# A graph layer with a ternary feed-forward: the down product's scale on ScalarE, and GpSimd's mean columns written four pairs ahead

### What does this kernel compute?

```python
# x: (10000, 512) f32; src, dst: (10000,) int32, sorted by dst; 8 heads of 64; F = 64
def _bitlinear(x, w):
    w_scale = jnp.clip(jnp.mean(jnp.abs(w)), EPS, None)
    w_q = jnp.clip(jnp.round(w / w_scale), -1.0, 1.0) * w_scale
    x_scale = 127.0 / jnp.clip(jnp.max(jnp.abs(x), axis=-1, keepdims=True), EPS, None)
    x_q = jnp.clip(jnp.round(x * x_scale), -128.0, 127.0) / x_scale
    return jnp.einsum('bsi,oi->bso', x_q, w_q)   # value; the rest is for gradients

def _L0_ffn_ref(x, w_up, w_down):
    h = _bitlinear(x, w_up)
    h = jax.nn.relu(h)
    h = jnp.clip(jnp.round(h), -128.0, 127.0)
    return _bitlinear(h, w_down)

x = x + _L0_gnn_ref(_layernorm(x, axis=-1), edge_index, Ws, Wb, a_w, a_b)   # attention over edges
x = x + _L0_ffn_ref(_layernorm(x, axis=-1)[None], w_up, w_down)[0]
```

### What was edited?

VectorE no longer computes sdn = top[DOWN] x qsc; ScalarE does, in its step after the square root and ahead of the ReLU, and signals `sdn_ready`, which VectorE waits for ahead of the output tiles. VectorE's wait on its own last mark goes. GpSimd writes the mean columns of pairs 0 to 3 before it waits for the corrected row, and those of pair q + 4 behind the gathers of pair q, where it waits for the last readers of that column, eight pairs back; the gathers of pair q need only the mark of columns that were written four pairs ago.

```diff
--- before.py
+++ after.py
@@ -334,6 +334,7 @@
         std_ready = sem("std_ready")
         qs_ready = sem("qs_ready")
         sup_ready = sem("sup_ready")
+        sdn_ready = sem("sdn_ready")
         qm_ready = [sem(f"qm_ready{k}") for k in range(2)]
         qt_ready = sem("qt_ready")
         qt_copied = [sem(f"qt_copied{k}") for k in range(2)]
@@ -666,6 +667,17 @@
             gp.sem_inc(pool_gate, 1)
             gp.indirect_dma_start(fixrow[:], None, rows, bass.IndirectOffsetOnAxis(ap=fix_idx[:], axis=0),
                                   bounds_check=lim_rows, oob_is_err=False).then_inc(fix_got, 16)
+            def means(q):
+                a = q % YS
+                if q < YS:
+                    gp.wait_ge(x_got4[a], 16)
+                else:
+                    gp.wait_ge(y_ready, q - YS + 1)
+                    gp.wait_ge(sq_done, q - YS + 1)
+                return ch.mark(gp.tensor_scalar(y_pair(a)[:, :, D], meanT[:, 2 * q:2 * q + 2], -0.5, None, ALU.mult))
+
+            put = [means(q) for q in range(FS)]
+
             gp.wait_ge(fix_ready, 1)
             gp.sem_inc(pool_gate, 1)
             gp.indirect_dma_start(rows, bass.IndirectOffsetOnAxis(ap=fix_idx[:], axis=0), fixrow[:], None,
@@ -680,12 +692,14 @@
                 wait(gp, y_ready, q - FS + 1)
                 if q == NQ - 1:
                     gp.wait_ge(tail_in, 16)
-                ch.link(gp.tensor_scalar(y_pair(a)[:, :, D], meanT[:, 2 * q:2 * q + 2], -0.5, None, ALU.mult))
+                ch.need(put[q])
                 gp.sem_inc(pool_gate, 1)
                 for k in range(2):
                     where = last_sb[:, 2 * q + k:2 * q + k + 1] if q < NQ - 1 else last_end[:, k:k + 1]
                     gp.indirect_dma_start(y_pair(a)[:, k, :], None, rows, bass.IndirectOffsetOnAxis(ap=where, axis=0),
                                           compute_op=ALU.add, bounds_check=lim_rows, oob_is_err=False).then_inc(rg_got[q % FS], 16)
+                if q + FS < NQ:
+                    put.append(means(q + FS))
 
 
         @block.scalar
@@ -842,9 +856,11 @@
                 if on(q0):
                     act.wait_ge(sq_done, q0 + 1)
                     act.activation(top[:, (a0 + 1) % 2, STD, :], sqsum[:, a0, :], ACT.Sqrt, bias=epsT[:], scale=1.0 / D).then_inc(std_ready, 1)
+                if on(q2):
+                    act.wait_ge(h_ready, q2 + 1)
+                    act.activation(sdn[:, m % 2, :], top[:, m % 2, DOWN, :], ACT.Copy, scale=qsc[:, 1:2]).then_inc(sdn_ready, 1)
                 if on(q1):
                     act.wait_ge(sup_ready, q1 + 1)
-                    wait(act, h_ready, q1)
                     act.wait_ge(up_done, q1 + 1)
                     for k in range(2):
                         ins = act.activation(hid[:, k, 0:F], up_ps[:, k * F:(k + 1) * F], ACT.Relu, scale=sup[:, a1 % 2, k:k + 1])
@@ -1430,15 +1446,13 @@
                     return ve.scalar_tensor_tensor(o_tile(a3 % 2, k), dn_ps[a3 % 2][:, k, :], sdn[:, a3 % 2, k:k + 1],
                                                    y_pair(a3)[:, k, 0:D], ALU.mult, ALU.add)
 
-                turn = ch.base + ch.n
-
                 if on(q2):
                     ve.wait_ge(relu_ready, q2 + 1)
                     mk["down"] = ch.mark(ve.tensor_reduce(t[:, DOWN, :], hid, AX.X, ALU.max))
                 if on(q3):
                     ve.wait_ge(dn_done, q3 + 1)
                     wait(ve, o_out[a3 % 2], 16 * behind(s, OLAG, 2, i, m))
-                    ch.need(turn)
+                    ve.wait_ge(sdn_ready, q3 + 1)
                     out_tile(0)
                 if on(q1) or on(q2):
                     if on(q1):
@@ -1467,8 +1481,6 @@
                 if on(q0):
                     ch.need(mk["amax"])
                     mk["up"] = ch.mark(ve.tensor_scalar(up[:, a0 % 2, :], up[:, a0 % 2, :], 1.0 / QMAX, None, ALU.mult))
-                if on(q2):
-                    mk["sdn"] = ch.mark(ve.tensor_scalar(sdn[:, a2 % 2, :], t[:, DOWN, :], qsc[:, 1:2], None, ALU.mult))
                 if on(q0):
                     ch.need(mk["up"])
                     ve.reciprocal(qsc_up[:, a0 % 2, :], up[:, a0 % 2, :]).then_inc(qs_ready, 1)
@@ -1479,7 +1491,7 @@
             for s in range(YS):
                 step(s, s)
             with ve.Fori(1, NQ // YS) as i:
-                ch.enter(i - 1, 5 * YS)
+                ch.enter(i - 1, 4 * YS)
                 for m in range(YS):
                     step(YS * i + m, m, i)
             ch.leave(NQ // YS - 1)
```

### Where does the old version spend its time?

The page is one execution under the profiler, slowest core; times in us unless marked ns, Lnnn a source line. Parts: engine busy times, 40 slices in busy tenths (PEclk is TensorE's granted clock), DMA queues, the critical chain, the costliest instruction groups (busy, mean ns, idle before and its releaser), DMA issues. The chain is left out here.

```text
span 663.6 us, 11521 instructions
## 1 busy us (share of the span) xinstructions
PE 540.5 (81%) x2848; PEld 399.9 (60%) x2848; DVE 553.5 (83%) x1502; ACT 435.4 (66%) x1016; POOL 416.6 (63%) x390
## 2 busy tenths in 40 slices
PE   5699989848998999999989999910677778788885
PEld 3466666635777777887868878700454445455553
DVE  7889888856878797988979979841789999999996
ACT  3288777734665665666656666212888899999994
POOL 4643354657577777777777775006777777777740
PEclk9699999959899999999989999955556675765555
DMA  8588898630233532344523443253699999999952
GB/s 234 185 281 288 311 301 272 214 89 5 84 101 100 177 121 85 100 166 136 191 84 101 149 148 99 100 197 48 110 266 298 292 297 299 302 297 299 287 166 97
DMA packets 54658, 122.39 MB, mean 184 GB/s; under 512 B 19449, under 2 KB 19449, under 8 KB 52200
## 3 DMA queue, kind: packets, MB, share of 16 engines
q1 hardware_dynamic: 31432, 86.64, 36.7%
q0 software_dynamic: 23200, 35.48, 25.4%
HBM read 87.41 MB, written 43.26 MB: 197 GB/s over the span
## 5 line engine op out<-in xcount | busy, mean ns | idle before, releaser
L951 PE MATMUL bank_pair<-Whi,xThi 128*128 128x512 f32 x320 | 134.8, 421 | 10.8 <-DVE vbuf L1282 10.8
L952 PE MATMUL bank_pair<-Wlo,xThi 128*128 128x512 f32 x320 | 128.0, 400 | 0.0
L589 POOL DMA_INDIRECT ssrc<-src_table,gather_i x80 | 85.0, 1062 | 28.0 <-issue 22.9
L594 POOL DMA_INDIRECT sdst<-dst_table,gather_i x80 | 86.7, 1084 | 24.4 <-issue 24.1
L755 ACT ACTIVATE xThi<-bank_pair 128x512 fp32r<-128x512 f32 x80 | 47.6, 595 | 78.8 <-PE bank_pair L933 74.5
L955 PE MATMUL bank_pair<-Whi,xTlo 128*128 128x512 f32 x320 | 87.0, 394 | 0.0
L951 PEld LDWEIGHTS bank_pair<-Whi,xThi 128*128 128x128 f32 x320 | 61.7, 193 | 23.3 <-ACT xThi L755 6.9
L955 PEld LDWEIGHTS bank_pair<-Whi,xTlo 128*128 128x128 f32 x320 | 60.8, 190 | 13.4
L952 PEld LDWEIGHTS bank_pair<-Wlo,xThi 128*128 128x128 f32 x320 | 62.1, 194 | 10.6
L696 ACT ACTIVATE xThi<-bank_pair 128x512 fp32r<-128x512 f32 x80 | 44.6, 592 | 30.7 <-PE bank_pair L872 30.5
L1216 DVE TENSOR_TENSOR xTlo<-bank_pair,xThi 128x512 fp32r<-128x512 f32 x80 | 54.7, 684 | 10.3 <-ACT xThi L755 10.2
(11 more groups left out here) (276 smaller groups left out, 1336.7 us busy)
## 6 DMA issues: line engine op xcount, KB each, us to landing
x_in<-in_x SPq DMA_DIRECT2D x54, 512.0 KB, 5.4
edge_rows<-row SPq DMA_DIRECT2D x19, 1064.0 KB
out<-prod SPq DMA_DIRECT2D x39, 512.0 KB, 5.1
xg<-in_x SPq DMA_DIRECT2D x15, 512.0 KB, 6.2
row<-in_x SPq DMA_DIRECT2D x9, 512.0 KB, 7.2
ssrc<-src_table,gather_i POOLq DMA_INDIRECT x80
sdst<-dst_table,gather_i POOLq DMA_INDIRECT x80
wide<-in_L_gnn_Ws SPq DMA_DIRECT2D x4, 256.0 KB, 5.8
```

The source lines that it names most:

```text
L589: gp.indirect_dma_start(ssrc[:, G % TB, r, :], None, src_table, bass.IndirectOffsetOnAxis(ap=gather_i[:, G, 1, r:r + 1], axis=0), bounds_c ...
L594: gp.indirect_dma_start(sdst[:, G % TB, r, :], None, dst_table, bass.IndirectOffsetOnAxis(ap=gather_i[:, G, 0, r:r + 1], axis=0), bounds_c ...
L951: pe.matmul(ps[:], hi, Whi[:, c, :], start=(c == 0), stop=False)
L952: pe.matmul(ps[:], hi, Wlo[:, c, :], start=False, stop=False)
```

### How long did it take before?

| what | value |
|---|---|
| median of 3 runs | 663.12 us (662.12 to 664.78) |
| the profiled execution's own time | 665.52 us |
| its span in the profile | 663.6 us |
| busy: TensorE, VectorE, ScalarE, GpSimd | 540.5, 553.5, 435.4, 416.6 us |
| busy from 506 to 560 us (54 us): TensorE, VectorE, ScalarE, GpSimd | 43.19, 52.44, 49.04, 40.35 us |
| mean columns ahead of the gathers (L683), mean of one | 744 to 801 ns, x38 |
| gather (L687), mean of one | 1597 to 1657 ns, x80 |
| sdn (L1471), mean of one | 304 ns, x39 |

### What did the forecast say?

GpSimd's gather issue was taken to bound the early feed-forward steps, then the engines' 4.69 us a pair. Savings of 3.3, 0.8, 1.5 and 1 us, 6.6 us less 0.5 us for semaphores, gave 657.0 us, 8 times in 10 651.0 to 663.0 us.

### Faster or slower?

The edit saved 0.86% of the run time.

| | before | after |
|---|---|---|
| median | 663.04 us (658.35 to 665.57, 16 runs) | 657.45 us (653.79 to 659.65, 16 runs) |
| ratio | | 0.9914, 95% interval 0.9895 to 0.9933 |
| span of the profiled execution | 663.6 us | 656.2 us |

The change makes the kernel 5.6 us faster. The two spans lie 7.4 us apart; 0.8 us of that is ahead of the feed-forward, whose first instruction on VectorE starts 0.8 us earlier in the trace of after.

A forecast was written before the change was run, and what follows sets the result against it.

The forecast's parts named there:

- The saving per pair on GpSimd: GpSimd, feed-forward: no wait for the mean columns in front of the gathers, estimated at 0.4 us less per pair.
- The start: GpSimd, ahead of the feed-forward's first gather: 0.8 us less without the wait for the mean columns.
- a pace of 4.69 us in all eleven steps: First 11 feed-forward steps: the engines set the pace instead of GpSimd, 11 x (4.99 - 4.69) = 3.3 us less.
- 1.5 us for the first ones being shorter still: Short first steps of the feed-forward: they no longer idle so long, about 1.5 us less.
- The engines' pace of 4.69 us: VectorE and ScalarE, feed-forward: about 4.69 us a pair once the data is there.
- 1 us of later waits for gathers: Feed-forward: 1 us less from later waits for gathers.
- The scale of the down product: Moved from VectorE, at most 0.05 us a pair there, into ScalarE's 0.39 us wait for the up product; counted as nothing.
- The strongest way to the other side: ScalarE: a new 0.29 us instruction lengthens each of 40 steps, 11.6 us more, 668 us; slower by over 0.5% given 0.11.
- The 0.5 us given back for semaphores: Deduction from the summed gain: 0.5 us back for semaphores.
- the 6.6 us of the sum: Whole kernel: the summed gain of the start, the pace, the short first steps and later waits, 6.6 us less.

### Why was the prediction right, and which terms were off?

**The main cause.** The kernel became 5.6 us faster (663.04 to 657.45 us, ratio 0.9914) because GpSimd no longer waits for the end of its own small instruction, the mean columns, before it issues a pair's two gathers. Its gap from the columns' end to the next gather fell from 0.80 to 0.16 us, and its own time per pair from 4.55 to 3.93 us. With GpSimd's part of the change alone, the columns written four pairs ahead and the scale left on VectorE, the kernel took 657.11 us (0.9912). With the whole change and one wait for the engine's own result put back behind the columns the gap was 0.82 us again and the kernel took 661.75 us (1.0015, 95% interval 0.9977 to 1.0053). The Trainium skill (GPSIMD Engine Reference, section 2.1 Instruction dispatch) states that the completion of a Pool instruction holds up only what waits on its semaphore, not the next Pool instruction. The traces agree: 0.16 us without the wait where nothing else holds GpSimd up, 0.80 to 0.82 us in most pairs with it.

**That the wait mattered at all.** The prediction read from the chain of waits that it stays on GpSimd up to 506.66 us, and that the first eleven steps took 54.87 us, more than the engines need. That held. Most of the gain lies in those steps: they take 50.70 us with the change and 50.01 us with GpSimd's part alone. After the change, the last gather in the chain is issued at 473.52 us, and GpSimd has 0% of the chain (before 4%). VectorE's waits for gathers behind the first pair's fell from 9.6 to 4.2 us; with the wait put back they were 11.0 us.

**The saving per pair on GpSimd**, estimated at 0.4 us: measured 0.62 us (4.55 to 3.93).

**The start**, 0.8 us: too large. From VectorE's first instruction of the feed-forward, which fills a padding column, to the first centring it was 11.15 us (448.49 to 459.64) and is 10.70 us (447.68 to 458.38), 0.45 us less. GpSimd's rows show why. Before, the corrected row's scatter ends at 450.27 us and the first gather starts at 453.00 us, 2.73 us later, with the columns (0.24 us) and the wait for them (0.84 us) in between. After, with both gone, it is still 2.32 us (449.51 to 451.83). So taking 1.08 us out brought only 0.41 us; what fills the rest was not tried. GpSimd's rows, before and then after:

```profile
449.25 1.02 POOL L671 DMA_INDIRECT edge_rows<-fixrow,fix_idx  x1 [10.66 <-DVEq L1409]
451.91 0.24 POOL L683 TENSOR_SCALAR x_in<-meanT 128x2 f32<-128x2 f32 x1 [1.64 <-issue]
453.00 1.67 POOL L687 DMA_INDIRECT x_in<-edge_rows,last_sb  x1 [0.84 <-POOL x_in L683]
...
448.43 1.08 POOL L683 DMA_INDIRECT edge_rows<-fixrow,fix_idx  x1 [10.02 <-DVEq L1425]
451.83 1.66 POOL L699 DMA_INDIRECT x_in<-edge_rows,last_sb  x1 [2.32 <-issue]
```

**The division of the first eleven steps.** The prediction expected 4.8 us there, near the measured 4.17 us, but mis-sized both parts. It had 3.3 us for a pace of 4.69 us in all eleven steps, and 1.5 us for the first ones being shorter still. The first three steps took 12.12 us, 1.95 us less than 3 x 4.69, where the prediction had 1.5 us. They were 14.55 us before and show the faster GpSimd most plainly, since VectorE has little to do in them (8.6 us busy in 14.55 us). The other eight took 38.58 us, 1.06 us more than 8 x 4.69, so that of the 3.3 us for the pace 2.2 us came. One step accounts for more than that shortfall: from pair 4 to pair 5 it took 6.17 us, 1.52 us of it a wait for pair 5's gathers. VectorE's centring of pairs 4 and 5 in the timeline of after:

```profile
474.95 0.88 DVE L1443 TENSOR_SCALAR wide<-xg 128x512 f32<-128x512 f32 x2
...
481.12 0.88 DVE L1443 TENSOR_SCALAR wide<-xg 128x512 f32<-128x512 f32 x2 [1.52 <-DMA xg<-edge_rows,last_sb]
```

**The engines' pace of 4.69 us** stands in the prediction without a row. It is what the steps from the twelfth start of a centring to the fortieth average before the change (131.42 us in 28 steps). With the change they average 4.64 us (129.97 us). Outside the first three steps the shortest is 4.43 to 4.44 us in every kernel, so most steps are still held up a little by something.

**1 us of later waits for gathers: not shown.** That stretch from the twelfth start to the fortieth took 1.45 us less in the trace of the change. But over all the traces it has no order: 129.97, 131.69 and 130.57 us where the columns are ahead throughout, 131.42, 130.36 and 131.33 us where each pair's are waited for, and 131.95 and 130.72 us in two executions of one kernel.

**The scale of the down product** was counted as nothing on ScalarE and at most 0.05 us a pair on VectorE. With it alone on ScalarE the kernel took 662.01 us, ratio 0.9991 (0.9958 to 1.0023). The strongest way to the other side, 0.29 us more in each of 40 steps of ScalarE, failed: the instruction does take 0.29 us, but it starts at 564.33 us, 0.19 us behind the square root whose end it overlaps, and the ReLU behind it still waits 0.18 us for TensorE. The 0.5 us given back for semaphores shows in no trace. So the 6.6 us of the sum, less that 0.5 us, stand against 5.6 us measured. The mechanism was right; that 657.0 us came so near to 657.45 us is in part luck, as the start, the pace and the short first steps were off in both directions and the 1 us of later waits was not shown.

**Where the rest of the faster pace went.** 0.62 us for each of 40 pairs would be 25 us. Only 5.6 us came, because a lead of the gathers is of use only until data is there whenever VectorE wants it, and before the change VectorE waited for gathers no more than 9.6 us in all behind the first pair's. With pairs 0 to 3 alone ahead, the kernel took 658.59 and 658.53 us (0.9928 and 0.9919); with all but these ahead, 659.69 us (0.9936). Each alone brings most of the gain, so the two parts overlap. Later GpSimd itself waits, for instance in this line of the timeline of after, where it waits for the load of its pair:

```profile
557.86 1.61 POOL L699 DMA_INDIRECT x_in<-edge_rows,last_sb  x1 [1.63 <-DMA x_in<-in_x]
```

**What stays open.** What lengthens single steps behind the twelfth from 4.44 us to 4.6 and more was not tried. The scale's own effect is known only within the interval above: up to 2.8 us of gain or 1.5 us of loss could hide in it.

### What carries over to other kernels?

An engine that prepares and issues transfers can be on the path when its time per round is near that of the engines it feeds, even if its busy share is 63%: measure it from start to start, and look at the fill of the pipeline by itself, where the fed engines' steps are short. Write what a transfer needs a few rounds ahead, so that the wait for the engine's own result is over when it is reached; moving the instruction without dropping the wait right behind it brought nothing here (ratio 1.0015). And when two changes each remove the same shortage, their gains don't add: 4.2 and about 5 us here, 5.7 us together.

### What did the runs show of the hardware?

A wait of GpSimd for its own instruction of two columns costs 0.64 us (0.80 against 0.16 us from its end to the next gather), more than the instruction itself, which lasts 0.21 to 0.25 us in the records where no gather is under way ahead of it.

How long a gather takes to land differs much within one execution. Chain and timeline of after: pair 0's second gather is issued at 453.80 us and its data is used at 458.38 us, 4.58 us later; pair 5's lands 7.57 us after its issue at 473.52 us, just when the first store and the first reload start. The timeline of SyncE's queue of after:

```profile
473.15 0.38 SPq L536 DMA_DIRECT2D out<-prod  x1
473.73 0.39 SPq L458 DMA_DIRECT2D x_in<-in_x  x1
```

The step from pair 4 to pair 5 is long in every trace (5.21 to 6.17 us), with a wait of VectorE for pair 5's gathers of 0.63 to 1.52 us in it, and a GpSimd that is faster by 0.62 us a pair did not remove that. That the store and the load cause it was not tried. By the Trainium skill (DMA: Bandwidth & Descriptors, section Anatomy of one DMA — SWDGE (gpsimd) path) a transfer issued from GpSimd takes 2.0 us and its bytes at 436 GB/s; for the 128 x 532 x 4 bytes of a gather here that is an estimate of 2.6 us. The trace of after has 3.0 us at the least and 6.9 us in the median (before 4.4 and 6.2 us), for gathers that add to what they find; here the measurement decides.
